# Pairwise bilinear recommender tower on 8 cores: four tall steps per TensorE summing turn and ten tall product buffers

## Chip, cores and metric

One Trainium2 chip, all eight of its cores, one launch. The batch of 2048 rows is split over the cores, 256 rows each; the cores do not exchange data. The metric is device time in microseconds of the slowest core.

## The reference

For each row of the batch, 32 embedding rows of 64 numbers are gathered from 32 tables. Each of the 496 pairs (i, j) of them has a 64x64 matrix of its own, and the pair's output is the number e_i · W_p · e_j. The 496 numbers and 16 dense ones go through a small network of three layers. All of it is float32.

```python
e = stack([tbl_f[ids[:, f]] for f in range(32)], axis=1)      # (2048, 32, 64)
left = einsum('bpd,pde->bpe', e[:, idx_i, :], W)              # 496 pairs, W (496, 64, 64)
z = sum(left * e[:, idx_j, :], axis=-1)                       # (2048, 496)
h = concatenate([z, dense_ctx], axis=1)                       # (2048, 512)
h = maximum(h @ W_top1 + b_top1, 0)                           # 512
h = maximum(h @ W_top2 + b_top2, 0)                           # 256
y = h @ W_top3
```

## The kernel before, in words

A core gathers its rows with 64 indirect DMAs on POOL's queue (L288), one for each half of the batch and each field; TensorE transposes them as they come (L428) and ScalarE copies them out (L314). The weights come in on SyncE's queue meanwhile. Then 62 steps of bilinear work follow, and then the three layers.

A step does 16 pairs for 128 rows (a flat step) or 8 pairs for 256 rows (a tall step). There are 30 flat and 32 tall steps, and a list (STEPS, L77 to L81) interleaves them: flat, tall, flat, tall, from step 0 to step 59, so flat steps have even numbers and tall steps odd ones, and steps 60 and 61 are tall. In each step TensorE computes the left factor into PSUM, as 64-row matmuls in the two row halves of the array (flat: L453, or L446 for the last two flat steps, 56 and 58; tall: L466). PSUM has NLEFT = 3 slots for left factors, used in turn: before the left factor of step k TensorE waits until the product of step k-3 has read its slot (L508 to L512).

VectorE multiplies each left factor by the right factor into an SBUF buffer (flat: L386, tall: L392). Every fourth tall step (LENT, L114: steps 1, 9, 17, 25, 33, 41 and 49) goes another way: ScalarE copies the left factor to SBUF (L329), which frees the PSUM slot, and POOL multiplies (L307). So VectorE has no multiplication in a lent step.

A flat product, rows on partitions, is summed along the free axis: ScalarE sums the first 8 pairs with 8 activations (L321), POOL halves the other 8 pairs twice (L297, L300), and VectorE finishes these five steps later with one reduction (L398, END_LAG = 5), put behind the multiplication of the step in hand. A tall product, dimensions on partitions, is summed by TensorE: `sum_tall` (L470 to L483) multiplies it by a matrix of ones and zeros in the four column groups of 32, 128-row matmuls into `sum_ps`. One call sums TURN tall steps. It is made in TensorE's loop after the left factor of step k, once the last tall step of the turn is SUM_LAG = 5 steps old:

```python
if given + TURN <= NTALL and AT["tall", given + TURN - 1] <= k - SUM_LAG:   # L519
    sum_tall(given)
    given += TURN
```

With TURN = 2 the calls stand after the left factors of steps 8, 12, 16, ... 60: fourteen, four steps apart. The last four tall steps are summed after the loop (L531), behind half of layer 1.

The tall products lie in a ring of NTALLS = 8 buffers: the multiplication of tall step n waits until the turn that summed step n-8 is done (L306, L391). TensorE raises `tall_summed` by one for each turn, and every waiter divides by TURN.

Of the kernel before, what the change touches and what calls it, by code (L numbers as in the profile page):

```python
# [99 lines left out]


NLEFT = 3
NFLATS, NTALLS, NLENTS = 4, 8, 2

ACT_PAIRS = 8

END_LAG = 5

TURN = 2
SUM_LAG = 5  # L110

CAREFUL = 2
# [5 lines left out]
def lent_before(k):  # L118
    return sum(j < k for j in LENT)


def dve_before(k):
    return k - lent_before(k)


def slot(k):
    return k % NLEFT if k < NSTEP - 1 else (NSTEP - 3) % NLEFT
# [27 lines left out]
def build():  # L155
# [14 lines left out]
    with ExitStack() as ctx:  # L170
# [70 lines left out]
        def tall_products(n):  # L241
            return tall[:, n % NTALLS, :].rearrange("p (h c) -> p h c", h=2)

        def tall_right(n):
            _, a = tall_twins(n)
            return x[:, a:a + 2, :, :].rearrange("p a t n -> p (a t n)").unsqueeze(1).broadcast_to([P, 2, BANK])
# [29 lines left out]
        def _(pool):  # L276
# [15 lines left out]
            for k in range(NSTEP):  # L292
# [9 lines left out]
                elif k in LENT:  # L302
                    n = STEPS[k][1]
                    pool.wait_ge(lent_copied, lent_before(k) + 1)
                    if n >= NTALLS:
                        pool.wait_ge(tall_summed, (n - NTALLS) // TURN + 1)  # L306
                    nc.gpsimd.tensor_tensor(tall_products(n), lent[:, lent_before(k) % NLENTS, :].rearrange("p (h c) -> p h c", h=2),  # L307
# [3 lines left out]
        def _(act):  # L311
# [20 lines left out]
            for k in range(NSTEP):  # L332
# [8 lines left out]
                if k in SUMS_AT:  # L341
                    c = SUMS_AT[k]
                    act.wait_ge(tall_summed, NTALL // TALL_CHUNKS * (c + 1) // TURN)
                    nc.scalar.activation(zT[:, c, :, :], sum_ps[:, :, :], ACT.Copy).then_inc(sums_ready, 1)
            act.wait_ge(z_in_psum, FLAT_CHUNKS)
            nc.scalar.activation(zT[:, NCH - 1, :, :], z_ps, ACT.Copy).then_inc(z_ready, 1)
            act.wait_ge(tall_summed, NTALL // TURN)
            nc.scalar.activation(zT[:, TALL_CHUNKS - 1, :, :], sum_ps[:, :, :], ACT.Copy).then_inc(sums_ready, 1)
# [10 lines left out]
        def _(dve):  # L359
# [28 lines left out]
            def multiply_tall(k):  # L388
                _, n = STEPS[k]
                if n >= NTALLS:  # L390
                    dve.wait_ge(tall_summed, (n - NTALLS) // TURN + 1)  # L391
                nc.vector.tensor_tensor(tall_products(n), left[:, slot(k), :, :], tall_right(n), ALU.mult).then_inc(prod_ready, 1)  # L392
# [27 lines left out]
        def _(pe):  # L420
# [49 lines left out]
            def sum_tall(n):  # L470

                last_step = AT["tall", n + TURN - 1]
                pe.wait_ge(prod_ready, dve_before(last_step + 1))
                pe.wait_ge(lent_ready, lent_before(last_step + 1))
                if n and n % (NTALL // TALL_CHUNKS) == 0:
                    pe.wait_ge(sums_ready, n * TALL_CHUNKS // NTALL)
                for i in range(n, n + TURN):
                    s = i % (NTALL // TALL_CHUNKS)
# [121 lines left out]
```

## Time and profile before

| | us |
|---|---|
| median of 3 runs | 188.94 (188.23 to 189.11) |
| profiled execution, its own time | 190.19 |
| its span, slowest core (core 1) | 188.6 |
| spans of the other cores | 179.8 to 186.4 |
| granted TensorE clock, mean of core 1 | 0.982 |
| PE busy of core 1 | 108.7 (58%) |
| DVE busy | 71.3 (38%) |
| ACT busy | 78.7 (42%) |
| POOL busy | 113.0 (60%) |

PE is TensorE's matmuls, PEld its weight loads, DVE VectorE, ACT ScalarE, POOL GpSimd. The shares are of the whole span and mix three stages: gathering until about 83 us, the 62 steps from there to 172 us, the layers to the end. Rows of the time line give the start of a group of instructions, the time to its last end, engine, line and operation; in brackets, the idle time before it and what ended it. Neighbouring PE rows overlap a little, since the ends of pipelined matmuls are modelled; the distance from start to start is what a group takes.

### The profile page before, as it was taken

How to read it: one execution, taken by the hardware profiler on the slowest of the kernel's cores; microseconds unless marked ns; L12 is line 12 of the kernel's file. 1: busy time of each engine (PE TensorE's matmuls, PEld its weight loads, DVE VectorE, ACT ScalarE, POOL GpSimd, SP SyncE). 2: the span in 40 equal slices, each digit the busy share in tenths (PEclk: the TensorE clock that was granted, in tenths of full speed). 3: DMA queues.
4: the chain of work that ended last, by engine and by line, in shares of the span. 5: the costliest groups of instructions: out<-in, count | busy, mean ns of one | idle time of the engine just before them, and what ended most of it. 6: DMA issues, size and time to landing. Idle time of an engine off the chain costs nothing.

```text
span 188.6 us, 3052 instructions; the slowest of 8 cores (179.8 to 188.6 us)
## 1 busy us (share of the span) xinstructions
PE 108.7 (58%) x856; PEld 68.8 (36%) x856; DVE 71.3 (38%) x88; ACT 78.7 (42%) x528; POOL 113.0 (60%) x140
## 2 busy tenths in 40 slices
PE   0001111231111111123739999999999999999995
PEld 0000000010000000010525655555676778886682
DVE  0000000000000000000237879898989798978011
ACT  0012110111111111110039598989899989854111
POOL 3777877777778777720209295868686867722000
PEclk9999999999999999999985899999999999999999
DMA  4999999811111111100000000000000000000000
GB/s 97 291 304 315 339 332 304 273 24 28 28 28 28 28 30 27 26 17 0 0 0 3 0 0 7 0 0 2 3 0 3 2 7 0 3 2 0 3 0 0
DMA packets 5506, 12.04 MB, mean 64 GB/s; under 512 B 2161, under 2 KB 2162, under 8 KB 5362
## 3 DMA queue, kind: packets, MB, share of 16 engines
q1 hardware_dynamic: 3442, 9.76, 16.3%
q0 software_dynamic: 2048, 2.10, 5.0%
q8 instruction: 7, 0.11, 0.3%
q14 instruction: 9, 0.07, 0.1%
HBM read 11.85 MB, written 0.00 MB: 63 GB/s over the span
## 4 chain that ended last, share of the span: by engine, by line
PE 46%; POOL 32%; issue 10%; another core or an unknown queue 7%; DMA 2%; ACT 1%; ACTq 0%; POOLq 0%
POOL rows L288 32%; PE left L466 16%; PE left L453 14%; PE sum_ps L480 8%; PE left L499 4%; PE left L446 2%; PE left L544 2%; DMA ids_sb<-ids 1%; DMA rows<-tbl,ids_sb 1%; ACT lent L329 1%; PE left L548 0%; PE x_ps L494 0%; ACT h2T L354 0%; PE left L550 0%
## 5 line engine op out<-in xcount | busy, mean ns | idle before, releaser
L386 DVE TENSOR_TENSOR flat<-left,rows 128x1024 f32<-128x1024 f32 x30 | 36.5, 1217 | 102.5 <-remote 96.4
L288 POOL DMA_INDIRECT rows<-tbl,ids_sb x64 | 60.6, 946 | 19.0 <-issue 17.0
L321 ACT ACTIVATE flat<-flat 128x64 f32<-128x64 f32 x240 | 57.5, 243 | 6.6 <-DVE flat L386 6.6
L428 PE MATMUL x_ps<-ident,rows 128*128 128x128 f32 x32 | 14.3, 446 | 69.6 <-DMA rows<-tbl,ids_sb 53.5
L321 ACT ACTIVATION_READ_ACCUMULATOR flat<-flat 128x1 f32 x240 | 45.2, 188 | 0.0
L466 PE MATMUL left<-x,w 64*128 64x256 f32 x256 | 36.9, 410 | 4.2 <-DVE flat L386 4.2
L297 POOL TENSOR_TENSOR flat<-flat 128x256 f32<-128x256 f32 x30 | 21.9, 729 | 26.9 <-DVE flat L386 26.9
L453 PE MATMUL left<-w,x 64*128 64x512 f32 (+2 forms) x192 | 33.3, 459 | 3.8 <-ACT lent L329 3.1
L314 ACT ACTIVATE x<-x_ps 128x128 f32<-128x128 f32 x32 | 8.9, 278 | 60.9 <-PE x_ps L428 38.1
L428 PEld LDWEIGHTS x_ps<-ident,rows 128*128 128x128 f32 x32 | 5.8, 182 | 77.7 <-issue 77.7
L466 PEld LDWEIGHTS left<-x,w 64*128 64x128 f32 x256 | 25.6, 201 | 19.0 <-issue 17.1
L392 DVE TENSOR_TENSOR tall<-left,x 128x1024 f32<-128x1024 f32 x25 | 30.4, 1218 | 1.6 <-PE left L466 1.2
L307 POOL TENSOR_TENSOR tall<-lent,x 128x1024 f32<-128x1024 f32 x7 | 16.6, 2370 | 6.6 <-ACT lent L329 6.5
L453 PEld LDWEIGHTS left<-w,x 64*128 64x128 f32 x192 | 17.4, 198 | 7.2 <-issue 5.8
L480 PE MATMUL sum_ps<-tall,picks 128*32 128x256 f32 x256 | 16.9, 385 | 0.0
L300 POOL TENSOR_TENSOR flat<-flat 128x128 f32<-128x128 f32 x30 | 13.7, 458 | 4.6 <-POOL flat L297 0.5
L329 ACT ACTIVATE lent<-left 128x1024 f32<-128x1024 f32 x7 | 7.2, 1025 | 15.1 <-remote 13.3
L480 PEld LDWEIGHTS sum_ps<-tall,picks 128*32 128x32 f32 x256 | 6.8, 109 | 9.6 <-issue 6.4
L398 DVE TENSOR_REDUCE z<-flat 128x8 f32<-128x128 f32 x30 | 8.2, 275 | 0.0
L499 PE MATMUL left<-zT,w_sb 128*128 128x256 f32 x32 | 7.4, 386 | 0.0
L314 ACT ACT_TABLE_LOAD x1 | 1.3, 1283 | 13.2 <-PE x_ps L428 13.2
L499 PEld LDWEIGHTS left<-zT,w_sb 128*128 128x128 f32 x32 | 5.9, 190 | 1.5 <-issue 0.7
(28 smaller groups left out, 23.0 us busy)
## 6 DMA issues: line engine op xcount, KB each, us to landing
w<-w_cross SPq DMA_DIRECT2D x15, 512.0 KB, 5.9
rows<-tbl,ids_sb POOLq DMA_INDIRECT x64
w_sb<-w SPq DMA_DIRECT2D x1, 1024.0 KB
w_sb<-w SPq DMA_DIRECT2D x1, 512.0 KB
w_own_sb<-w_own SPq DMA_DIRECT2D x1, 256.0 KB
ids_sb<-ids SPq DMA_DIRECT2D x1, 32.0 KB, 2.3
z<-dense SPq DMA_DIRECT2D x1, 16.0 KB
w_sb<-w SPq DMA_DIRECT2D x1, 1.0 KB
```

The source lines that it names most:

```text
L288: pool.indirect_dma_start(rows[:, t, f, :], None, tables[f], bass.IndirectOffsetOnAxis(ap=ids[:, t, f:f + 1], axis=0),).then_inc(rows_load ...
L297: nc.gpsimd.tensor_tensor(pairs[:, :, 0:D // 2], pairs[:, :, 0:D // 2], pairs[:, :, D // 2:D], ALU.add).then_inc(halved, 1)
L300: nc.gpsimd.tensor_tensor(pairs[:, :, 0:D // 4], pairs[:, :, 0:D // 4], pairs[:, :, D // 4:D // 2], ALU.add).then_inc(quartered, 1)
L307: nc.gpsimd.tensor_tensor(tall_products(n), lent[:, lent_before(k) % NLENTS, :].rearrange("p (h c) -> p h c", h=2), tall_right(n), ALU.mul ...
L321: last = nc.scalar.activation(pair, pair, ACT.Copy, accum_out=z[:, t, c, at + r:at + r + 1])
L386: nc.vector.tensor_tensor(out, factors, right, ALU.mult).then_inc(prod_ready, 1)
L392: nc.vector.tensor_tensor(tall_products(n), left[:, slot(k), :, :], tall_right(n), ALU.mult).then_inc(prod_ready, 1)
L428: nc.tensor.transpose(x_ps[:, i % K1, :], pair, ident[:, :]).then_inc(x_in_psum, 1)
L453: last = nc.tensor.matmul(at[:, h, col:col + 2 * n * D], x[halves(h), m, t, :], w[halves(h), c, col:col + 2 * n * D], start=True, stop=True)
L466: last = nc.tensor.matmul(left[:, slot(k), h, u * ROWS:(u + 1) * ROWS], w[halves(h), i, col:col + P], x[halves(h), m, :, :].rearrange("p t ...
L480: last = nc.tensor.matmul(sum_ps[32 * g:32 * (g + 1), :, :].rearrange("p t n -> p (t n)"), picks[:, 30 - 2 * s:62 - 2 * s], tall[:, i % NT ...
L499: got = nc.tensor.matmul(h1_ps[:, q, :], w1[:, c, q * P:(q + 1) * P], zT[:, c, :, :].rearrange("p t n -> p (t n)"), start=first and q % 2 ...
```

## The change

The turn is made four tall steps long instead of two, and the ring of tall products gets ten buffers instead of eight.

```diff
-NFLATS, NTALLS, NLENTS = 4, 8, 2
+NFLATS, NTALLS, NLENTS = 4, 10, 2
-TURN = 2
+TURN = 4
```

By L519 the calls of `sum_tall` then stand after the left factors of steps 12, 20, 28, 36, 44, 52 and 60: seven, eight steps apart, with twice the matmuls in each. The matmuls, their operands and their order within a turn stay.

## Rows read from the trace of the kernel before

**Rows 1.** Busy time by stretch, core 1, eight steps between two turns; then core 5, early.

```profile
core 1: us, PE busy (x) PEld busy (x) DVE busy (x) ACT busy (x) POOL busy (x), PEclk, DMA share, GB/s
120.32:129.82 9.50, 9.50 (x82) 5.30 (x81) 8.88 (x12) 8.77 (x67) 7.00 (x10) 1.00 0.00 0
...
92.00:97.50 5.50, 5.39 (x32) 2.56 (x28) 5.50 (x7) 5.08 (x42) 4.08 (x5) 1.00 0.01 3
```

**Rows 2.** Time line of PE, core 1, left factors of steps 20 to 26 and turns.

```profile
119.36 1.02 PE L453 MATMUL left<-w,x 64*128 64x512 f32 x4
120.32 1.07 PE L480 MATMUL sum_ps<-tall,picks 128*32 128x256 f32 x16
121.32 1.13 PE L466 MATMUL left<-x,w 64*128 64x256 f32 x8
122.28 1.02 PE L453 MATMUL left<-w,x 64*128 64x512 f32 x4
123.14 1.03 PE L466 MATMUL left<-x,w 64*128 64x256 f32 x8
124.11 1.13 PE L453 MATMUL left<-w,x 64*128 64x512 f32 x4
125.17 1.07 PE L480 MATMUL sum_ps<-tall,picks 128*32 128x256 f32 x16
126.18 1.13 PE L466 MATMUL left<-x,w 64*128 64x256 f32 x8
127.14 1.02 PE L453 MATMUL left<-w,x 64*128 64x512 f32 x4
```

**Rows 3.** Time line of DVE, core 1, products of steps 20 to 26.

```profile
121.39 1.21 DVE L386 TENSOR_TENSOR flat<-left,rows 128x1024 f32<-128x1024 f32 x1
122.64 1.23 DVE L392 TENSOR_TENSOR tall<-left,x 128x1024 f32<-128x1024 f32 x1
123.78 0.28 DVE L398 TENSOR_REDUCE z<-flat 128x8 f32<-128x128 f32 x1
123.97 1.21 DVE L386 TENSOR_TENSOR flat<-left,rows 128x1024 f32<-128x1024 f32 x1
125.11 1.21 DVE L392 TENSOR_TENSOR tall<-left,x 128x1024 f32<-128x1024 f32 x1
126.43 1.21 DVE L386 TENSOR_TENSOR flat<-left,rows 128x1024 f32<-128x1024 f32 x1
128.42 1.22 DVE L386 TENSOR_TENSOR flat<-left,rows 128x1024 f32<-128x1024 f32 x1 [0.59 <-PE left L453]
```

**Rows 4.** Time line of PE, core 1: two turns back to back, after the loop.

```profile
176.11 1.94 PE L480 MATMUL sum_ps<-tall,picks 128*32 128x256 f32 x32
177.97 3.72 PE L499 MATMUL left<-zT,w_sb 128*128 128x256 f32 x16
```

**Rows 5.** Time line of PE, core 5, left factors of steps 6 and 7.

```profile
94.11 1.13 PE L453 MATMUL left<-w,x 64*128 64x512 f32 x4
95.24 1.13 PE L466 MATMUL left<-x,w 64*128 64x256 f32 x8
```

**Rows 6.** Time line of DVE, core 5, products of steps 3 and 4.

```profile
92.75 1.22 DVE L392 TENSOR_TENSOR tall<-left,x 128x1024 f32<-128x1024 f32 x1
93.88 1.22 DVE L386 TENSOR_TENSOR flat<-left,rows 128x1024 f32<-128x1024 f32 x1
```

**Rows 7.** The page's groups: ScalarE's sums and its copy of a lent left factor.

```profile
L321 ACT ACTIVATE flat<-flat 128x64 f32<-128x64 f32 x240 | 57.5, 243 | 6.6 <-DVE flat L386 6.6
L329 ACT ACTIVATE lent<-left 128x1024 f32<-128x1024 f32 x7 | 7.2, 1025 | 15.1 <-remote 13.3
```

**Rows 8.** Time line of DVE, core 1: products of steps 8, 13 and 53.

```profile
106.89 1.22 DVE L386 TENSOR_TENSOR flat<-left,rows 128x1024 f32<-128x1024 f32 x1
113.14 1.23 DVE L392 TENSOR_TENSOR tall<-left,x 128x1024 f32<-128x1024 f32 x1
161.14 1.23 DVE L392 TENSOR_TENSOR tall<-left,x 128x1024 f32<-128x1024 f32 x1
```

**Rows 9.** Time line of PE, core 1: a left factor of step 58.

```profile
166.52 1.90 PE L446 MATMUL left<-w_own_sb,x 64*128 64x64 f32 x32
```

**Rows 10.** Busy time by stretch, core 1, just ahead of the steady steps (columns as in rows 1).

```profile
97.00:104.00 7.00, 5.32 (x18) 3.17 (x20) 5.00 (x5) 6.49 (x48) 4.63 (x5) 0.58 0.01 2
```

## The prediction

> **What bounds the kernel now.** The gathering before 83 us and the layers after 172 us hold no turn ahead of the tail, so I read only the 62 steps. The first view is busy time by stretch. Eight steps between two turns take 9.50 us, and PE reads busy for 9.50, DVE for 8.88, ACT for 8.77 [rows 1]. That looks like a TensorE bound, with turns as its waste. But in core 5's early stretch DVE reads 5.50 of 5.50 while PE reads 5.39 of 5.50 [rows 1], and there it is VectorE that sets the pace, as rows 5 and 6 will show. A full PE column is no proof, so I go on to the time lines and follow who waits for whom.
>
> *PE's prices* [rows 2], start to start: a left factor 0.86 us (122.28 to 123.14), one ahead of a turn 0.96, a turn of two tall steps 1.00, the left factor behind it 0.96. Two turns back to back take 1.86 [rows 4], so 16 matmuls cost 0.86 where nothing is switched. One turn's switching in and out costs 0.10 + 0.14 + 0.10 = 0.34.
>
> *DVE's prices* [rows 3]: 1.14 us from one multiplication to the next, 1.33 where a reduction stands between (122.64 to 123.97). Eight steps hold seven multiplications and four reductions: 7 x 1.14 + 4 x 0.19 = 8.74 us.
>
> *The legs between them.* A multiplication that waits starts 0.19 us (tall) or 0.26 us (flat) after the recorded end of its left factor: 121.32 + 1.13 = 122.45 to 122.64, and 127.14 + 1.02 = 128.16 to 128.42 [rows 2, 3]. The other way, the left factor of step k waits for product k-3. Product 21 ends at 122.64 + 1.23 = 123.87, left factor 24 starts at 124.11: 0.24 later, and 0.11 later than its rhythm. Such a held left factor also delays what follows by 0.10: turn 8 starts 1.06 behind it instead of 0.96 [rows 2, 3]. On core 5 two left factors in a row start 0.14 after products 3 and 4 (92.75 + 1.22 = 93.97 to 94.11; 93.88 + 1.22 = 95.10 to 95.24) [rows 5, 6]. I take 0.24 where a reduction follows the product, 0.14 where a multiplication does.
>
> So now both engines are nearly bound, and three PSUM slots tie them. In each turn DVE eats its lead, then waits 0.59 us once in eight steps [rows 3]; in return PE is held once, at step 24. Going by these prices from turn to turn gives the 9.50 us that the row shows.
>
> **The change, part by part.**
>
> *Seven turns fewer in the loop.* PE saves 7 x 0.34 = 2.4 us, if PE's own time sets the end. Without any wait, eight steps would cost it 6 x 0.86 + 2 x 0.96 + 1.86 = 8.94 us.
>
> *Each turn is longer.* It takes 1.86 instead of 1.00, and in that time no left factor is made. What lies ahead of it are at most three filled slots. I walk through one period of eight steps, with the multiplication of step 21, the first behind a turn, at 0. Multiplications 22, 23 and 24 start at 1.33, 2.47 and 3.80, DVE being behind. Step 25 is lent and takes no DVE multiplication. Left factor 27 needs the slot of 24, whose product ends at 3.80 + 1.22 = 5.02: it starts at 5.26. Left factor 28 starts 0.96 later, at 6.22, as its slot, that of 25, has been copied out. The turn starts at 7.18, left factor 29 at 7.18 + 1.86 = 9.04, and multiplication 29 at 9.04 + 1.13 + 0.19 = **10.36**. That is one whole period: **10.36 against 9.50 us**. Ahead of it multiplication 28 starts near 7.9, ends near 9.1, and DVE idles for some 1.2 us. Before, a turn followed step 24, where PE is held, and used up the wait; now PE is held at each of steps 24 to 27 and then leaves DVE without left factors for the whole of a long turn.
>
> *The copy of step 25.* ScalarE sums product 22 from 2.65 for 8 x 0.243 = 1.94 us and then copies for 1.03 [rows 7], to about 5.65. Left factor 28 could start at 5.8 and does at 6.22: 0.4 us of cover. POOL's lent product is summed only a turn later and waits on nobody's path. The other sums of flat products get a longer period and so more room.
>
> *The ring.* Tall step n waits for the turn that holds n-10, which PE issued at least eight steps earlier: step 29 holds tall 14 and needs tall 4, summed behind left factor 20. It costs nothing, and is covered by PE's own order, since left factor 29 is queued behind that turn. Eight buffers would do no harm to the walk either, so it gains nothing. The waits that `tall_summed` is divided for stay at the same steps.
>
> *The head.* The turn after step 8 goes. Product 8 ends at 106.89 + 1.22 = 108.11 [rows 8], so left factor 11 starts at 108.35, 12 at 109.31, the turn at 110.27, left factor 13 at 112.13, and multiplication 13 at 113.45 instead of 113.14 [rows 8]: +0.3. Bounds: -1.2, if a whole turn with its switching is gained, and +0.86, one period's loss.
>
> *The tail.* Steps 56 and 58 take PE about 1.73 to 1.9 us [rows 9], so there DVE keeps up and PE sets the pace; one turn of two goes, -0.34. Bounds: 0 and -0.7. The last four tall steps are summed in one run already.
>
> *Sum.* From multiplication 13 to 53 are five periods, 161.14 - 113.14 = 48.00 us [rows 8]. After: 5 x 10.36 = 51.80, so +3.80. One of the five holds two transposes besides; they fall into PE's wait and cost nothing extra. With the head +0.3 and the tail -0.34: **+3.8 us**. The profiled execution took 190.19, 1.25 above the median of 188.94; against it that is 194.0, against the median **192.7 us**. The steps of all cores are alike, so which core is slowest matters little. Bounds of the legs: with 0.14 everywhere a period is 10.26, with 0.10 lost twice 10.46; five periods give 0.5 to either side, head and tail about as much: 191.6 to 193.8.
>
> *A rule beside the row.* DVE, which empties PSUM with ACT, needs 8.74 of each period. The Trainium skill (TensorEngine Tiling (Array Packing), Performance Considerations, PSUM Bottleneck) says that tiling speeds up TensorE but not the emptying of PSUM, which may then bind. By that rule alone the five periods could shrink to 43.7 us but no further, a gain of 4.3; by the walk they grow by 3.8, and I go by the walk.
>
> **The rivals.**
>
> *A: TensorE is the bound, and the switches are saved (faster).* For it: PE reads busy for all of 9.50 us [rows 1]. Each of five periods would lose 0.34 and the hold at step 24 (0.11 + 0.10), 2.75 in all, head and tail 0.34 each: -3.4, **185.5 us**. It decides where PE is not held at left factor 27: from left factor 21 (at 9.04 - 10.36 = -1.32) it would come there after 0.96 + 5 x 0.86, at 3.94, against 5.26 by the walk, so product 24 would have to be 1.3 us earlier. Against it: core 5, where nothing but products held left factors back [rows 5, 6]. The Trainium skill (TensorEngine Tiling (Array Packing), Tiling Modes, Key Properties) says that changing the tiling mode drains TensorE; the 0.34 agrees, and by that rule the change gains. Chance 0.12.
>
> *B: gain and loss cancel.* The legs shrink when PE has stood waiting, or a product is released earlier than its record ends. Even with the 0.24, 0.10 and 0.19 all gone a period is 9.83, so the five give +1.2; with the head's lower bound of -1.2 and the tail that is -0.3, **188.6 us**. Nothing in the rows shows such legs. Chance 0.08.
>
> *C: ScalarE's copy becomes the link.* If the copy of the lent step ends over 0.4 us later than I think, left factor 28 and the turn slip with it. A copy (1.03) later slips each period by 0.6: +3.0 more, **195.7 us**. Against it: ACT has 8.77 of work in a period that grows to 10.36 [rows 1]. Chance 0.06.
>
> *D: the clock.* PE idles more in pieces, and its granted clock falls, as it stood at a mean of 0.58 from 97 to 104 us [rows 10], between its two levels of 1.2 and 2.4 GHz. One period at the low level would cost some 9 us: **202 us**. Against it: core 5 kept 1.00 with PE held by products [rows 1]. Chance 0.02.
>
> **How the numbers follow.** The walk's case has 0.72: 192.7 us, its own range 191.6 to 193.8. About 0.5%, 0.9 us, is what a measurement of this kernel can tell from no change. Faster is A, 0.12; the same is B, 0.08; slower is the walk, C and D, 0.80. The range leaves out A and D and the far end of C: 189.0 to 195.0.
>
> **What would show it.** In the changed profile turns should stand as 32 matmuls of 1.86 us, eight steps apart; the period should be near 10.4 us; DVE should wait near 1.2 us for the tall left factor behind each turn (now 0.59 for a flat one); left factors 25 to 27 should start 0.14 to 0.24 after products 22 to 24; PEclk should stay at 1.00. A period under 9.5 with DVE near 8.74 busy would prove A; a left factor 28 that follows the end of the copy, C. If the period is right and the time is not, my step of adding five periods to the slowest core is wrong.

## The result and the profile after

The changed kernel takes 192.62 us (median of 6, 192.36 to 194.4) against 188.82 in the same session, a ratio of 1.0226 (95% interval 1.018 to 1.0271): it is slower. In a later session it measured 1.0165 (1.0127 to 1.0204). Ratios leave out executions in which the cores of a die ran some per cent longer; medians count all. The profiled execution took 194.4 us with a span of 192.8, again on core 1, so it stands 1.8 us above the median, as the one of before stood 1.25 above its own.

Busy time by stretch, core 1 after, from the product of step 21 to that of step 29 (columns as in rows 1):

```profile
124.64:134.89 10.25, 9.87 (x82) 5.40 (x80) 8.97 (x11) 8.65 (x67) 6.97 (x10) 1.00 0.01 2
```

Eight steps take 10.25 us instead of 9.50 [rows 1]. TensorE has fewer switches and more busy time, 9.87, because a left factor's record lasts 1.02 to 1.13 us though the next can start after 0.86 [rows 2], so that short waits leave no gap; no engine is full; the clock is at 1.00. The column that was full before was no proof then, and no column names the bound now. The time lines do. PE, core 1 after, left factors 21 to 29 and both turns (beside rows 2 and 4):

```profile
121.45 1.94 PE L480 MATMUL sum_ps<-tall,picks 128*32 128x256 f32 x32
123.32 1.13 PE L466 MATMUL left<-x,w 64*128 64x256 f32 x8
124.28 1.02 PE L453 MATMUL left<-w,x 64*128 64x512 f32 x4
125.14 1.03 PE L466 MATMUL left<-x,w 64*128 64x256 f32 x8
126.12 1.13 PE L453 MATMUL left<-w,x 64*128 64x512 f32 x4
127.44 1.13 PE L466 MATMUL left<-x,w 64*128 64x256 f32 x8 [0.19 <-DVE flat L386]
128.46 1.13 PE L453 MATMUL left<-w,x 64*128 64x512 f32 x4
129.79 1.13 PE L466 MATMUL left<-x,w 64*128 64x256 f32 x8 [0.20 <-DVE flat L386]
130.73 1.05 PE L453 MATMUL left<-w,x 64*128 64x512 f32 x4
131.71 1.93 PE L480 MATMUL sum_ps<-tall,picks 128*32 128x256 f32 x32
133.57 1.14 PE L466 MATMUL left<-x,w 64*128 64x256 f32 x8
```

DVE, core 1 after, products 21 to 29 without the reductions (beside rows 3):

```profile
124.64 1.23 DVE L392 TENSOR_TENSOR tall<-left,x 128x1024 f32<-128x1024 f32 x1 [1.32 <-PE left L466]
...
125.97 1.22 DVE L386 TENSOR_TENSOR flat<-left,rows 128x1024 f32<-128x1024 f32 x1
127.10 1.22 DVE L392 TENSOR_TENSOR tall<-left,x 128x1024 f32<-128x1024 f32 x1
...
128.43 1.21 DVE L386 TENSOR_TENSOR flat<-left,rows 128x1024 f32<-128x1024 f32 x1
...
129.84 1.23 DVE L386 TENSOR_TENSOR flat<-left,rows 128x1024 f32<-128x1024 f32 x1
131.10 1.22 DVE L392 TENSOR_TENSOR tall<-left,x 128x1024 f32<-128x1024 f32 x1
...
132.43 1.21 DVE L386 TENSOR_TENSOR flat<-left,rows 128x1024 f32<-128x1024 f32 x1
134.89 1.23 DVE L392 TENSOR_TENSOR tall<-left,x 128x1024 f32<-128x1024 f32 x1 [1.25 <-PE left L466]
```

Read the two together as a ring. Product 24 runs from 128.43 to 129.64; left factor 27, which takes its slot, starts at 129.79; 28 at 130.73; the turn at 131.71, 1.86 us long; left factor 29 at 133.57; and product 29 at 134.89, after 1.25 us in which VectorE had nothing. Before, VectorE waited 0.59 once in such a stretch [rows 3]. Left factors 24 to 27 start 0.25, 0.25, 0.14 and 0.15 us after the products whose slots they take. Left factor 28 takes the slot of lent step 25, whose copy on ScalarE ends at 130.21, 0.52 us ahead:

```profile
129.21 1.00 ACT L329 ACTIVATE lent<-left 128x1024 f32<-128x1024 f32 x1
```

Where the 4.2 us between the two spans lie, core 1. Products 13 and 53 after, and the first matmul of layer 1:

```profile
114.38 1.23 DVE L392 TENSOR_TENSOR tall<-left,x 128x1024 f32<-128x1024 f32 x1 [1.25 <-PE left L466]
...
165.71 1.23 DVE L392 TENSOR_TENSOR tall<-left,x 128x1024 f32<-128x1024 f32 x1 [1.28 <-PE left L466]
```
```profile
176.48 3.72 PE L499 MATMUL left<-zT,w_sb 128*128 128x256 f32 x16
```

From product 13 to 53 it is 51.33 us instead of 48.00 [rows 8]: +3.33. From there to layer 1 10.77 instead of 11.10 (172.24 before): -0.33. Behind that both take the same to 0.04. The rest, +1.24, lies ahead of product 13; from product 8 to 13 it is 6.40 instead of 6.25 (106.89 to 113.14 [rows 8]), so about 1.1 us of it come before any turn could matter. Core 1's start scatters by that much: in the same kernel profiled again, product 13 starts at 112.99. On core 5 product 13 to 53 takes 48.00 before and 51.33 after (107.08 to 158.41), to the hundredth what core 1 shows. Ahead of product 13 the two differ: from product 8 on, core 5 goes from 5.65 us (98.79 to 104.44) to 6.39, +0.74, and core 1 only from 6.25 to 6.40. Before the change VectorE waited 1.19 us for product 10 on core 1, whose granted clock had stood at 0.58 just ahead [rows 10], and 0.60 on core 5.

### The profile page after: what moved, and what is told of

It is laid out like the page before. It is cut to its first block, busy times and chain, and to the rows that moved or that the text cites. A ratio compares the mean times of both kernels' runs of the same rounds, so it can differ in the third digit from the quotient of the medians.

```text
span 192.8 us, 3034 instructions; the slowest of 8 cores (184.6 to 192.8 us)
## 1 busy us (share of the span) xinstructions
PE 109.7 (57%) x856; PEld 70.0 (36%) x856; DVE 71.6 (37%) x88; ACT 77.9 (40%) x528; POOL 112.8 (59%) x140
## 4 chain that ended last, share of the span: by engine, by line
POOL 38%; issue 21%; PE 17%; another core or an unknown queue 8%; DVE 6%; ACT 5%; DMA 2%; DVEq 0%; POOLq 0%; ACTq 0%
POOL rows L288 31%; POOL flat L297 4%; PE left L466 4%; DVE flat L386 4%; ACT flat L321 4%; PE left L499 4%; PE sum_ps L480 3%; POOL flat L300 2%; PE left L446 2%; PE left L453 2%; PE left L544 2%; DVE z L398 2%; DMA rows<-tbl,ids_sb 1%; DMA ids_sb<-ids 1%
## 5 line engine op out<-in xcount | busy, mean ns | idle before, releaser
L466 PE MATMUL left<-x,w 64*128 64x256 f32 x256 | 37.9, 416 | 7.8 <-DVE flat L386 7.7
L466 PEld LDWEIGHTS left<-x,w 64*128 64x128 f32 x256 | 26.2, 200 | 23.2 <-issue 22.2
L480 PE MATMUL sum_ps<-tall,picks 128*32 128x256 f32 x256 | 15.5, 382 | 0.0
L480 PEld LDWEIGHTS sum_ps<-tall,picks 128*32 128x32 f32 x256 | 7.5, 109 | 7.7 <-issue 3.4
```

What stands on the lines that cost most here:

```text
L466: last = nc.tensor.matmul(left[:, slot(k), h, u * ROWS:(u + 1) * ROWS], w[halves(h), i, col:col + P], x[halves(h), m, :, :].rearrange("p t ...
L480: last = nc.tensor.matmul(sum_ps[32 * g:32 * (g + 1), :, :].rearrange("p t n -> p (t n)"), picks[:, 30 - 2 * s:62 - 2 * s], tall[:, i % NT ...
```

## The experiments

**The ring, alone and left out.** Ten buffers with turns of two, and turns of four with eight buffers:

```diff
-NFLATS, NTALLS, NLENTS = 4, 8, 2
+NFLATS, NTALLS, NLENTS = 4, 10, 2
```

> Turns of two as before, ring of ten instead of eight. Theory (three PSUM slots and the long turn): nothing in a period's loop touches the ring, so 188.9 us as before, period 9.50 us. Rival (the ring): if the wait for a ring buffer or the place of the buffers in SBUF is what changed, a part of the +3.8 us shows here, 190 to 192.7 us.

> Turns of four, ring of eight. Theory: each ring wait is met by a turn that TensorE issued before, so the same as the changed kernel, 192.6 us, period 10.26 us. Rival (the ring): with eight buffers some multiplication waits for its turn, and the time goes above 192.6 us by one wait of 0.5 to 2 us for each turn, 195 us or more.

The first measured 1.0006 (0.998 to 1.0031) of before: nothing. The second 192.43 us, 1.0192 (1.0154 to 1.023), with the period of the changed kernel. Core 7, products 21 and 29:

```profile
122.54 1.23 DVE L392 TENSOR_TENSOR tall<-left,x 128x1024 f32<-128x1024 f32 x1 [1.25 <-PE left L466]
132.80 1.23 DVE L392 TENSOR_TENSOR tall<-left,x 128x1024 f32<-128x1024 f32 x1 [1.25 <-PE left L466]
```

The ring does nothing either way; the whole change is the length of the turn.

**The same long turns in another place.** SUM_LAG 7 puts each turn behind left factor 22 of a period, SUM_LAG 8 behind 23:

```diff
-SUM_LAG = 5
+SUM_LAG = 7
```

> The changed kernel, with each turn made two steps later (behind left factor 22 of a period instead of 20), so that the lent step is the second tall step behind it instead of the third. Same turns, same number. Theory: the loop through the slots is shorter, since fewer products on VectorE stand between the turn and the left factor ahead of the next one; the walk gives a period of 9.7 us instead of 10.26, in all 190.0 us (189.5 to 190.8). Rival (a long turn costs by its length or its switching, wherever it stands): 192.6 us, period 10.26 us.

> The changed kernel, with each turn three steps later (behind tall left factor 23 of a period). Theory: the walk gives a period of 9.6 us, in all 189.6 us (189.0 to 190.6). Rival (length or switching by itself): 192.6 us, period 10.26 us.

With 7: 190.88 us, 1.0094 (1.0058 to 1.0131). Core 7, the tall product behind a turn, and the next:

```profile
124.34 1.22 DVE L392 TENSOR_TENSOR tall<-left,x 128x1024 f32<-128x1024 f32 x1 [0.61 <-PE left L466]
133.95 1.23 DVE L392 TENSOR_TENSOR tall<-left,x 128x1024 f32<-128x1024 f32 x1 [0.61 <-PE left L466]
```

The period is 9.61 us (9.7 forecast): turns of the same length, with the same switching, cost 0.65 less a period. But the time came down by less than forecast, to the upper end of its range and a little over. The number of turns in the loop did not stay, as I had written: the seventh leaves it and is made with the final one, 64 matmuls behind half of layer 1, and the left factor of step 61 waits for a product:

```profile
170.17 1.13 PE L466 MATMUL left<-x,w 64*128 64x256 f32 x8 [0.97 <-DVE tall L392]
...
175.10 3.66 PE L480 MATMUL sum_ps<-tall,picks 128*32 128x256 f32 x64
```

From product 55 (163.22) to the end of the span it is 26.08 us, against 24.99 before. That tail, 1.1 us, was missing in the expectation.

With 8: 192.06 us, 1.0165 (1.0127 to 1.0203), a miss. Core 5, the flat products of steps 24, 26 and 32:

```profile
125.04 1.22 DVE L386 TENSOR_TENSOR flat<-left,rows 128x1024 f32<-128x1024 f32 x1 [0.68 <-PE left L453]
126.76 1.22 DVE L386 TENSOR_TENSOR flat<-left,rows 128x1024 f32<-128x1024 f32 x1 [0.30 <-PE left L453]
...
134.90 1.22 DVE L386 TENSOR_TENSOR flat<-left,rows 128x1024 f32<-128x1024 f32 x1 [0.69 <-PE left L453]
```

The period is 9.86, not 9.6. Here the lent step is the next one behind the turn's first, so VectorE waits a second time, 0.30 us for left factor 26, and the flat left factor behind a turn takes its 1.13 + 0.26 until the product starts, against 1.13 + 0.19 for a tall one. Here, too, the last turn leaves the loop: from product 53 (160.55) to the end of the span it is 29.75 us, against 27.13 in the changed kernel. So only the period speaks for the theory, and less than forecast; the whole time is nearer to the rival's 192.6, and cannot be told from the 192.43 of turns of four with eight buffers in the same session.

**Moving the lent step instead of the turn.**

```diff
-LENT = [AT["tall", n] for n in range(0, NTALL - 4, 4)]
+LENT = [AT["tall", n] for n in range(3, NTALL - 4, 4)]
```

> The changed kernel, with turns where they are (behind steps 12, 20, 28, ...), but the lent steps moved by two steps towards the turn ahead: 7, 15, 23, ... instead of 1, 9, 17, 25, ..., so that the lent step is the second tall step behind a turn. Theory: the loop is the same as with later turns, a period of 9.6 us, and the tail keeps its last turn in the loop; so most of the loss is gone, 189.3 us (188.6 to 190.2). Rival (a long turn costs by itself): 192.6 us.

It took 190.85 us, 1.0101 (1.0061 to 1.0141), above the theory's range and below the rival. Core 1, products 21 and 29:

```profile
122.04 1.23 DVE L392 TENSOR_TENSOR tall<-left,x 128x1024 f32<-128x1024 f32 x1 [0.62 <-PE left L466]
131.77 1.22 DVE L392 TENSOR_TENSOR tall<-left,x 128x1024 f32<-128x1024 f32 x1 [0.61 <-PE left L466]
```

The steady period is 9.73 (9.6 forecast), but the one with the two transposes took 9.97 and the last one, with flat steps of many small matmuls, 10.04; product 13 to 53 takes 49.14 us (112.37 to 161.51). So about two thirds of the 3.33 us came back with not one turn fewer or shorter. In the last period the flat product of step 48 starts 0.62 us after the recorded end of its left factor (152.95 + 1.16), where step 40 shows 0.26; that is about the 0.3, and why it is so stays open.

```profile
152.95 1.16 PE L453 MATMUL left<-w,x 64*128 64x128 f32 x16
154.73 1.23 DVE L386 TENSOR_TENSOR flat<-left,rows 128x1024 f32<-128x1024 f32 x1 [0.52 <-DVE z L398]
```

The changed kernel itself ran beside it:

> The changed kernel itself beside the two others on one chip, for their ratio: 192.6 us, period 10.26 us, by any theory.

192.59 us, 1.0165, period 10.26 us (123.24 to 133.50).

**Faster products.** If slow products make the long turn dear, it should pay once they are quick (part of the edit; the tall products alike):

```diff
-nc.vector.tensor_tensor(out, factors, right, ALU.mult)
+w = out.shape[-1] // 2
+nc.vector.tensor_tensor(out[..., 0:w], factors[..., 0:w], right[..., 0:w], ALU.mult)
```

> Turns of two, and VectorE multiplies only the first half of each run of columns, so that a multiplication costs about 0.7 us instead of 1.2; the other half is left out (the buffers are zeroed once while the rows are gathered). Theory: products no longer hold left factors, TensorE alone sets the pace, a period is 6 x 0.86 + 2 x 0.96 + 2 x 1.00 + 0.2 = 9.28 us instead of 9.50, in all about 187.7 us. This run is the base for the next one.

> Turns of four and the ring of ten with the same halved multiplications. Theory (the long turn costs only because slow products tie three slots): now the sign turns, a period is 8.94 us or ScalarE's own 8.8 to 9.0, and the kernel is 1.5 to 2.5 us faster than the one with turns of two and halved products, about 185.5 us. Rival (a long turn costs by itself, or its switching): slower than that kernel, by up to 3.8 us, 189 us or more.

A multiplication takes 0.69 us then. 188.07 us with turns of two (ratio to before 0.9992, 0.9945 to 1.004), 186.2 with turns of four (0.989, 0.9814 to 0.9966). The intervals just touch; the periods do not. Busy time from turn to turn, turns of two on core 1 first, then turns of four on core 3:

```profile
118.65:127.94 9.29, 9.29 (x82) 5.31 (x80) 5.60 (x12) 8.66 (x67) 7.01 (x10) 1.00 0.00 0
```
```profile
119.33:128.36 9.03, 9.03 (x82) 5.47 (x81) 5.58 (x12) 8.66 (x66) 7.34 (x10) 1.00 0.00 0
```

9.29 (9.28 forecast) and 9.03 (8.94): the sign turns. VectorE idles even longer behind a long turn than in the changed kernel, core 3:

```profile
122.52 0.69 DVE L399 TENSOR_TENSOR tall<-left,x 128x512 f32<-128x512 f32 x1 [2.18 <-PE left L474]
```

So idle time behind a turn need not cost anything. Left factors 22 to 28 stand 0.86 to 0.87 us apart (122.16 to 127.33): no product holds them any more, and TensorE's own work sets the period to 0.09. ScalarE and POOL did the same work here as in the changed kernel, so neither of them held its period at 10.26.

**Shorter turns at the same places.**

```diff
-for i in range(n, n + TURN):
+for i in range(n, n + TURN, 2):
```

> The changed kernel, but each turn sums only two of its four tall products (the other two are left out), so a turn is 1.00 us long and still stands every eight steps. Theory: the turn lies in the loop at its full length, and a period shrinks by 0.86 to 9.40 us; with 0.86 less in head, step 60 and tail, 185.7 us. If TensorE's own time were the bound, 8.94 - 0.86 = 8.08 us, VectorE's 8.74 would bind and the time be 182.4 us.

185.84 us (0.9879, 0.9781 to 0.9977). PE, core 3, two turns:

```profile
118.77 1.07 PE L480 MATMUL sum_ps<-tall,picks 128*32 128x256 f32 x16
128.16 1.07 PE L480 MATMUL sum_ps<-tall,picks 128*32 128x256 f32 x16
```

The period is 9.39 (9.40 forecast): 0.86 off the turn is 0.87 off the period. VectorE's own 8.74 is not reached, nor TensorE's 8.08, so neither's capacity binds, but the ring of waits.

**Turns of one.**

```diff
-TURN = 2
+TURN = 1
```

> Turns of one tall step, 28 in the loop, ring of eight. Theory: each turn costs 0.43 + 0.34 us of TensorE, no left factor is held, TensorE alone sets the pace, a period is 9.96 us against 9.50; with 0.7 each in head and tail, 191.2 to 192.6 us. If switching were free, TensorE would need 8.6 us, VectorE's 8.74 would bind, and it would be 185 us.

194.77 us (1.0348, 1.0242 to 1.0454), above the range. The period is right: four turns take 9.97 us (9.96 forecast), which prices one switching at 0.34 once more. PE, core 1, two such turns, and the one that starts the second half of the tall sums:

```profile
128.44 0.64 PE L480 MATMUL sum_ps<-tall,picks 128*32 128x256 f32 x8
130.93 0.64 PE L480 MATMUL sum_ps<-tall,picks 128*32 128x256 f32 x8
...
145.38 0.64 PE L480 MATMUL sum_ps<-tall,picks 128*32 128x256 f32 x8 [1.90 <-ACT zT L344]
```

This turn waits 1.90 us for ScalarE to copy the first half's sums out of `sum_ps`, which ScalarE does behind its sums of a flat product. With turns of two or four the next turn is four or eight steps away, here it is two. I had left that out.

**Merging where TensorE is the bound.** In the tail the change gave 0.33 us back. First try, on the kernel of before:

```diff
-if given + TURN <= NTALL and AT["tall", given + TURN - 1] <= k - SUM_LAG:
+while k != 56 and given + TURN <= NTALL and AT["tall", given + TURN - 1] <= k - SUM_LAG:
```

> The kernel before, turns of two, but the turn behind step 56 is put off and made together with the one behind step 60, where the two long left factors of steps 56 and 58 make TensorE the bound. Theory: one switching less where TensorE is the bound, 0.34 us faster than before, 188.6 us, hardly more than the measurement can tell. Rival (TensorE is not the bound there either): no gain, 188.9 us, or a loss as in the steady steps, 189.7 us.

1.0021 (0.9994 to 1.0047). My condition put the turn behind step 57 and merged nothing, so this run says nothing of the theory. With `while not 56 <= k < 60` the two are one:

> The kernel before, turns of two, but the last two turns of the loop, behind steps 56 and 60, made as one behind step 60. (The run before this one put the first of them behind step 57 instead, and so merged nothing.) Theory: between steps 53 and 61 TensorE sets the pace, and one switching less gives back 0.33 us, as the changed kernel showed there: from the product of step 53 to layer 1 10.77 us instead of 11.10, in all 188.6 us beside 188.9, hardly more than the measurement can tell. Rival (products hold the left factors here too): 11.10 us or more, no gain.

188.77 us beside 189.12, 0.9979 (0.9947 to 1.001). Product 53 and layer 1, core 1:

```profile
160.88 1.23 DVE L392 TENSOR_TENSOR tall<-left,x 128x1024 f32<-128x1024 f32 x1
```
```profile
171.66 3.72 PE L499 MATMUL left<-zT,w_sb 128*128 128x256 f32 x16
```

10.78 us instead of 11.10. The stretch shows the gain; the whole time cannot tell it from none.

## Why the prediction was right, and where it was off

- *The mechanism.* The walk named the ring of waits (product 24, left factors 27 and 28, turn, left factor 29) and VectorE's idle time of 1.2 us behind the turn; the time lines show these, link by link. Moved turns and moved lent steps, shorter turns and quicker products each changed the period in the direction that this ring demands, to within 0.15 us of the forecast, but with SUM_LAG 8 only to 0.26. Rival A's price was right (0.34 a switch: turns of one, and the tail), its place wrong: it holds only where products do not hold left factors.
- *The period*, 10.36: it is 10.25 to 10.29. The mis-sized term is the leg from product 24 to left factor 27. I took 0.24 because a reduction follows the product; it is 0.15, while product 22, which no reduction follows, has 0.25. The five periods are 51.33 us where I had 51.80, 0.47 too much.
- *The head*, +0.3 from product 8 to 13: +0.15, on core 1. On core 5 it is +0.74, near the upper bound of +0.86; I had read this term on core 1 alone. *The tail*, -0.34: -0.33. *The ring of ten*, nothing: nothing.
- *The sum.* These terms give +3.15 us in the profiles, where I had +3.8. The medians moved by 3.8, and by 3.6 in the later session. So part of the closeness of 192.7 is luck: some half a microsecond is in none of these terms; ahead of product 8 the slowest core scatters by about 1 us, and I cannot assign the rest to the change.
- *Rivals B, C and D.* The legs did not shrink below 0.14; left factor 28 follows 27 by 0.94 and no copy holds it; PEclk of core 1 stayed at 1.00 from product 8 to the layers (108 to 176.5 us).
- *The two rules.* The Trainium skill (TensorEngine Tiling (Array Packing), Tiling Modes, Key Properties) says that changing the tiling mode drains TensorE. The trace agrees in that a switch costs time, 0.34 us; the gain that hung on it shows only with halved products and in the tail. The Trainium skill (TensorEngine Tiling (Array Packing), Performance Considerations, PSUM Bottleneck) says that tiling does not speed up the emptying of PSUM, which may become the bottleneck. The trace agrees in part: the products on VectorE do hold TensorE, but not by VectorE's capacity, 8.74 us a period, as no run with whole products came below 9.39.

## What to carry to other kernels

Batching work on an engine to save its switching pays only while that engine's own work sets the period. The batch also lies at full length in the ring of waits through the buffers; where that ring takes longer than the engine's own work, as here (10.26 against 8.94 us), the saving is lost, and where the consumer is quick, as with halved products, it is kept. Walk once around this ring with start times from the trace, the consumer's included, before trusting a column that is full: with three slots a batch of 1.86 us cost 0.76 us a period, though it removed 0.34 us of real waste. And the place of a batch beside the steps that relieve the consumer can matter as much as its length: shifting it by two steps gave 0.65 of the 0.76 back.

## What the runs showed of the hardware that was not expected

- A TensorE that waits reads as almost busy: 9.87 of 10.25 us, though the eight steps need 8.94. Only two idle gaps of 0.2 show, as the waits hide in the modelled ends of the matmuls ahead.
- The leg from a product's end to the held left factor has two values, 0.14 to 0.15 and 0.24 to 0.26 us, in the same kernel and for the same kinds of step. What picks one is open: a reduction behind the product does not.
